# A graph network kernel: a new order in the first edge loop, its first gathers and feature loads begun in the second node pass, and its wait for the node stores moved

**Trace summary.** One profiled execution on the slowest core, in us unless ns is written; L12 is line 12 of the kernel. 1 busy time (PEld: TensorE's weight loads), 2 busy tenths in 40 slices (PEclk: granted clock), 3 DMA queues, 4 the chain that ended last, 5 costly groups with the idle time before them and its releaser, 6 DMA issues. The chain is left out here.

```text
span 2084.7 us, 31013 instructions
## 1 busy us (share of the span) xinstructions
PE 1536.9 (74%) x7718; PEld 993.5 (48%) x7718; DVE 1771.9 (85%) x5369; ACT 1490.7 (72%) x3215; POOL 1283.2 (62%) x1010
## 2 busy tenths in 40 slices
PE   2888888732889896899999964666666677777772
PEld 2777777500556564555555542444444324443432
DVE  6999999698767684999999973788888969999993
ACT  2999999774545465999999963788888845554551
POOL 3766666387888713755555617876666007888887
PEclk9999999955899998999999986999999979999996
DMA  5999999498999955999999956777777433344331
GB/s 163 295 292 287 286 292 287 140 309 252 302 303 309 294 158 154 304 300 306 298 312 306 304 177 147 182 204 193 199 199 196 134 100 101 102 104 109 102 94 41
DMA packets 325714, 450.10 MB, mean 216 GB/s; under 512 B 83614, under 2 KB 247980, under 8 KB 319266
## 3 DMA queue, kind: packets, MB, share of 16 engines
q1 hardware_dynamic: 175952, 295.78, 46.7%
q10 hardware_dynamic: 69586, 90.21, 14.5%
q0 software_dynamic: 80000, 62.14, 12.4%
HBM read 244.71 MB, written 205.20 MB: 216 GB/s over the span
## 5 line engine op out<-in xcount | busy, mean ns | idle before, releaser
L1171 POOL DMA_INDIRECT out_rows<-gram,scai x200 | 290.9, 1455 | 173.0 <-ACT gram L1437 111.3
L434 POOL DMA_INDIRECT mean_d<-gram,scai x200 | 242.1, 1210 | 230.5 <-issue 123.7
L1194 POOL DMA_INDIRECT xa<-mean_d,srci x200 | 246.0, 1230 | 159.7 <-issue 98.9
L408 POOL DMA_INDIRECT bufs<-in_x,srci x200 | 242.2, 1211 | 138.0 <-issue 83.4
L1134 PE MATMUL bank<-bufs,w2s 128*128 128x512 f32 x392 | 215.7, 632 | 34.3 <-DVE bufs L1080 34.0
L614 PE MATMUL bank<-hn 128*128 128x129 f32 x1568 | 192.3, 281 | 55.2 <-ACT hn L579 52.4
L614 PEld LDWEIGHTS bank<-hn 128*128 128x128 f32 x1568 | 182.9, 195 | 66.7 <-ACT hn L579 63.7
L676 POOL DMA_INDIRECT xa<-in_x,dsti x104 | 135.1, 1299 | 60.0 <-issue 31.1
L1141 PEld LDWEIGHTS bank<-ident,bufs 128*128 128x128 f32 x784 | 97.7, 141 | 104.5 <-issue 101.8
L676 POOL DMA_INDIRECT hn<-in_x,dsti x96 | 125.2, 1304 | 34.3 <-issue 33.7
L1080 DVE SCALAR_TENSOR_TENSOR bufs<-bank,bn,bufs 128x512 f32<-128x512 f32 x196 | 144.4, 737 | 0.1
(11 more groups left out here) (257 smaller groups left out, 4560.2 us busy)
## 6 DMA issues: line engine op xcount, KB each, us to landing
mean_d<-bufs ACTq DMA_DIRECT2D x25, 2000.0 KB
xa<-in_x SPq DMA_DIRECT2D x25, 1024.0 KB, 7.0
xa<-in_x SPq DMA_DIRECT2D x50, 512.0 KB, 6.3
xp<-in_x SPq DMA_DIRECT2D x24, 1024.0 KB, 6.9
xp<-in_x SPq DMA_DIRECT2D x48, 512.0 KB, 6.3
out_rows<-xa SPq DMA_DIRECT2D x48, 512.0 KB
out_rows<-xp SPq DMA_DIRECT2D x48, 512.0 KB
hs_d<-bufs SPq DMA_DIRECT2D x50, 250.0 KB, 7.0
```

The costliest lines, as they stand in the source:

```text
L408: nc.gpsimd.indirect_dma_start(dest[k][:, t, :], None, table[:, :], bass.IndirectOffsetOnAxis(ap=index[:, col:col + 1], axis=0)).then_inc( ...
L434: nc.gpsimd.indirect_dma_start(mean_d[:, :], bass.IndirectOffsetOnAxis(ap=scai[:, col:col + 1], axis=0), mean_rows[c % 4][:, t, :], None, ...
L1171: nc.gpsimd.indirect_dma_start(out[:, :], bass.IndirectOffsetOnAxis(ap=scai[:, col:col + 1], axis=0), rows[k][:, t, :], None, bounds_check ...
L1194: nc.gpsimd.indirect_dma_start(ag[c % HF][:, t, :], None, mean_d[:, :], bass.IndirectOffsetOnAxis(ap=srci[:, col:col + 1], axis=0)).then_i ...
```

**Old kernel.**

| what | value |
|---|---|
| time, median of 3 runs | 2099.81 us (2085.03 to 2100.77) |
| the profiled execution | 2086.41 us, span 2084.7 us |
| busy in the span: TensorE | 1536.9 us (74%) |
| VectorE | 1771.9 us (85%) |
| ScalarE | 1490.7 us (72%) |
| GpSimd | 1283.2 us (62%) |
| in 1400 to 1500 us, first edge loop: VectorE, ScalarE, TensorE, GpSimd | 82.62, 83.58, 65.19, 60.99 us of 100 |
| transfers there | 73% of the time of 16 DMA engines, 199 GB/s |
| in 1800 to 1900 us, last edge loop: VectorE, GpSimd | 100.00, 81.98 us of 100 |

**Computes.**

```python
h = maximum(layernorm(x), 0)
# first layer
m = elu(batchnorm(concat(h[src], edge_attr) @ W1 + b1))
agg = segment_sum(m, dst) / maximum(count(dst), 1)
x = x + elu(batchnorm(concat(h, agg) @ W2 + b2))
# second layer
h = maximum(layernorm(x), 0)
q, k, v = h @ Wq.T + bq, h @ Wk.T + bk, h @ Wv.T + bv
s = (q[dst] * k[src]).sum(head) / 4
a = exp(s - segment_max(s, dst)); a = a / (segment_sum(a, dst) + 1e-16)
x = x + segment_sum(a * v[src], dst) @ Wo.T + bo
```

**Patch.** Six edits. (1) GpSimd gathers the means of the first four chunks at the end of its work in the node pass, into `mean_rows` (which the edge loop now uses for the gathered means), and SyncE loads the features of the first two chunks after its last store; both use buffers that are free there. (2) SyncE no longer waits for all stores at the end of the node pass. It waits for those of slots 2 to 7 at the start of the edge loop, and VectorE waits for slots 0 and 1 before it first writes `ob`, which now lies in them. (3) On ScalarE `evacuate` stands first in a turn. (4) On TensorE `project` stands ahead of `back`. (5) In the last edge loop the running maxima lie in one row, so that three of four copies of a carry fall away. (6) There TensorE adds the rows `x1` with one product of 512 columns, ahead of the four others.

```diff
@@ -1014,7 +1014,25 @@
-        g_store = [sem(f"g_store{k}") for k in range(SLOTS)]
+        g_store = [nc.alloc_semaphore(name=f"g_store{k}") for k in range(SLOTS)]
+        HX, HF = 6, 4
+        h_hs, h_ag = ([nc.alloc_semaphore(name=f"h_{n}{k}") for k in range(HF)] for n in ("hs", "ag"))
+        hs = [b[:, 0:CE] for b in buf[12:14] + spare[16:18]]
+
+        def all_stored(eng, slots):
+
+            for k in slots:
+                eng.wait_ge(g_store[k], 16 * ((HALVES + SLOTS - 1 - k) // SLOTS))
+
+        def load_features(eng, c):
+            eng.dma_start(hs[c % HF], whole(hs_d, c)).then_inc(h_hs[c % HF], 16)
+
+        def gather_means(pool, c):
+            for t in range(TE):
+                col = c * TE + t
+                nc.gpsimd.indirect_dma_start(mean_rows[c % HF][:, t, :], None, mean_d[:, :],
+                                             bass.IndirectOffsetOnAxis(ap=srci[:, col:col + 1], axis=0)
+                                             ).then_inc(h_ag[c % HF], 16)
         g_norm, g_relu, g_tr, g_ht, g_y, g_exp, g_cut, g_elu, g_back, g_sum = (
             sem("g_" + n) for n in ("norm", "relu", "tr", "ht", "y", "exp", "cut", "elu", "back", "sum"))
@@ -1054,8 +1072,8 @@
                         sp.wait_ge(m_scat[c % 4], 16 * TE * (c // 4))
                         load_means(sp, c)
                 pipelined(sp, HALVES, [(0, load), (2, load_next_means), (5, keep)])
-                for k in range(SLOTS):
-                    sp.wait_ge(g_store[k], 16 * ((HALVES + SLOTS - 1 - k) // SLOTS))
+                for c in range(2):
+                    load_features(sp, c)
             @block.vector
             def _(dve):
@@ -1093,6 +1111,8 @@
                     put_means(pool, c)
                 for k in range(4):
                     pool.wait_ge(m_scat[k], 16 * TE * in_slot(k))
+                for c in range(HF):
+                    gather_means(pool, c)
             @block.scalar
             def _(act):
@@ -1148,10 +1168,8 @@
         earlier = len(held)
-        HX, HF = 6, 4
         h_xd, h_xs = ([sem(f"h_{n}{k}") for k in range(HX)] for n in ("xd", "xs"))
         h_keep, h_ob = [sem(f"h_keep{k}") for k in range(4)], sem("h_ob")
-        h_hs, h_ag = ([sem(f"h_{n}{k}") for k in range(HF)] for n in ("hs", "ag"))
         h_qst = [sem(f"h_qst{k}") for k in range(2)]
         h_atr, h_at, h_y, h_exs, h_exd, h_elu, h_tr, h_x1 = (
             sem("h_" + n) for n in ("atr", "at", "y", "exs", "exd", "elu", "tr", "x1"))
@@ -1174,10 +1192,11 @@
             return ready, transfers
         with nc.Block() as block:
-            ag, xs, xd = ([tiles(b) for b in q] for q in (spare[0:4], spare[4:10], spare[10:16]))
-            hs = [b[:, 0:CE] for b in spare[16:20]]
+            ag = mean_rows
+            ob, xs, xd = ([tiles(b) for b in q] for q in (spare[0:4], spare[4:10], spare[10:16]))
             nd, ns = ([tiles(b) for b in q] for q in (spare[20:22], spare[22:24]))
-            aT, xes, zs, xed, zd, hT, qo = ([b[:, 0:CE] for b in buf[q:q + 2]] for q in range(0, 14, 2))
+            aT, xes, zs, xed, zd, hT = ([b[:, 0:CE] for b in buf[q:q + 2]] for q in range(0, 12, 2))
+            qo = [b[:, 0:CE] for b in spare[18:20]]
             pA, pX, pZ, pT, pK, pQ = (bank[i] for i in (0, 3, 4, 5, 6, 7))
             pY = bank[1:3]
@@ -1187,16 +1206,14 @@
             @block.gpsimd
             def _(pool):
                 release(earlier)
-                for c in range(ECH):
+                for c in range(HF, ECH):
                     after(pool, h_atr, c, HF)
-                    for t in range(TE):
-                        col = c * TE + t
-                        nc.gpsimd.indirect_dma_start(ag[c % HF][:, t, :], None, mean_d[:, :],
-                                                     bass.IndirectOffsetOnAxis(ap=srci[:, col:col + 1], axis=0)
-                                                     ).then_inc(h_ag[c % HF], 16)
+                    gather_means(pool, c)
             @block.sync
             def _(sp):
+                all_stored(sp, range(2, SLOTS))
+
                 def load_rows(c, k):
                     after(sp, h_ns, c, HX)
                     move_edges(sp, xs[c % HX], edge_rows(xs_d, c), h_xs[c % HX])
@@ -1205,7 +1222,7 @@
                 def keep_rows(c, k):
                     after(sp, h_ob, c)
-                    move_edges(sp, edge_rows(x1_d, c), mean_rows[k], h_keep[k])
+                    move_edges(sp, edge_rows(x1_d, c), ob[k], h_keep[k])
                 pipelined(sp, ECH, [(5, keep_rows), (0, load_rows)])
                 for k in range(4):
                     sp.wait_ge(h_keep[k], 32 * in_slot(k))
@@ -1268,14 +1285,14 @@
                     after(act, h_put, c)
                     act.dma_start(whole(q_d, c), qo[c % 2]).then_inc(h_qst[c % 2], 16)
-                def load_features(c, k):
-                    after(act, h_y, c, HF)
-                    act.dma_start(hs[c % HF], whole(hs_d, c)).then_inc(h_hs[c % HF], 16)
-                for c in range(3):
-                    load_features(c, c)
-                pipelined(act, ECH, [(2, elu_source), (2, elu_target), (10, keep_queries), (5, logs), (8, evacuate),
+                def load_next(c, k):
+                    if c + 3 < ECH:
+                        after(act, h_y, c + 3, HF)
+                        load_features(act, c + 3)
+                load_features(act, 2)
+                pipelined(act, ECH, [(8, evacuate), (2, elu_source), (2, elu_target), (10, keep_queries), (5, logs), 
                                      (6, normalize_source), (5, roots), (0, mean),
-                                     (0, lambda c, k: load_features(c + 3, k), ECH - 3), (9, put)])
+                                     (0, load_next), (9, put)])
                 for r in range(2):
                     act.wait_ge(h_qst[r], 16 * ((ECH + 1 - r) // 2))
@@ -1318,7 +1335,7 @@
                     after(pe, h_ht, c)
                     after(pe, h_put, c, 1)
                     nc.tensor.matmul(pQ[:, 0:CE], wqT[:, :], hT[c % 2], start=True, stop=True).then_inc(h_q, 1)
-                pipelined(pe, ECH, [(3, transpose), (0, mean_back), (7, back), (1, project), (8, queries)])
+                pipelined(pe, ECH, [(3, transpose), (0, mean_back), (1, project), (7, back), (8, queries)])
             @block.vector
             def _(dve):
@@ -1356,7 +1373,9 @@
                     after(dve, h_x1, c)
                     if c >= 4:
                         dve.wait_ge(h_keep[k], 32 * (c // 4))
-                    nc.vector.tensor_tensor(mean_rows[k], xd[c % HX], bom[0:TP, :].unsqueeze(1).to_broadcast([TP, TE, 128]),
+                    if c == 0:
+                        all_stored(dve, range(2))
+                    nc.vector.tensor_tensor(ob[k], xd[c % HX], bom[0:TP, :].unsqueeze(1).to_broadcast([TP, TE, 128]),
                                             ALU.add).then_inc(h_ob, 1)
                 def normalize_target(c, k):
@@ -1384,7 +1403,8 @@
         with nc.Block() as block:
             fin, x1 = mean_rows, [tiles(b) for b in buf[4:8]]
             qs, oo, ee = ([b[:, 0:CE] for b in q] for q in (spare[0:4], spare[4:8], spare[8:12]))
-            mx = [b[:, 0:CE + 1] for b in spare[16:20]]
+            ring = hn[0][:, :, :].rearrange("p t f -> p (t f)")
+            mx = [ring[:, k * CE:k * CE + CE + 1] for k in range(4)]
             dd = [b[:, 0:CE] for b in spare[20:24]]
             kq, wv = ([b[:, 0:CE] for b in spare[q:q + 2]] for q in (12, 14))
             nb, ll, aa = ([b[:, 0:CE] for b in q] for q in (buf[8:10], buf[10:12], buf[0:4]))
@@ -1462,16 +1482,17 @@
                     after(pe, i_attn, c)
                     pe.wait_ge(i_x1[k], loaded(c, k, 2))
                     after(pe, i_out, c, 2)
+                    nc.tensor.matmul(pO[c % 2][0:TP, :].rearrange("p (t f) -> p t f", t=TE), ident[0:TP, 0:TP], x1[k],
+                                     start=True, stop=False)
                     for t in range(TE):
-                        into = pO[c % 2][0:TP, t * 128:(t + 1) * 128]
-                        nc.tensor.matmul(into, aa[k][:, t * TP:(t + 1) * TP], woT[:, :], start=True, stop=False)
-                        last = nc.tensor.matmul(into, ident[0:TP, 0:TP], x1[k][:, t, :], start=False, stop=True)
+                        last = nc.tensor.matmul(pO[c % 2][0:TP, t * 128:(t + 1) * 128], aa[k][:, t * TP:(t + 1) * TP],
+                                                woT[:, :], start=False, stop=t == TE - 1)
                     last.then_inc(i_o, 1)
                 pipelined(pe, ECH, [(6, output), (1, scores), (1, marks), (0, keys), (2, values)])
             @block.vector
             def _(dve):
-                nc.vector.memset(mx[3], 0.0)
+                nc.vector.memset(mx[0][:, 0:1], 0.0)
                 nc.vector.memset(ll[1], 0.0)
                 nc.vector.memset(oo[3], 0.0).then_inc(i_first, 1)
                 dve.wait_ge(i_first, 1)
@@ -1488,9 +1509,10 @@
```

(5 more changed lines are left out.)

**Effect.** The kernel now needs 3.4% less time.

The changed kernel took 2027.87 us (median of 4 runs, 2023.68 to 2035.12) against 2100.29 us before (4 runs, 2085.03 to 2106.72): a ratio of 0.9664, 95% interval 0.9612 to 0.9716, about 72 us less.

The account below looks back on a forecast made before the run. The prediction took vector and scalar engine to share the first edge loop's bound. Savings of 25 + 52 + 3 = 80 us from 2099.8 gave 2020; it predicted 2018 us, 8 times in 10 between 1995 and 2046.

Parts of the forecast that it names:

- the passage: Second node pass to first edge loop: early gathers bring the first addition from 1284.59 to near 1260 us, saving about 25.
- the loop: First edge loop: the new order cuts a chunk from 7.87 to 6.7 us over about 45 chunks, saving 52 us.
- the last loop: Last edge loop: three of four one-column copies fall away on the always busy vector engine, saving an estimated 3 us.
- The loop's new bound: First edge loop: a chunk expected at 6.7 us, a little above the scalar engine's 6.61 us of work.
- counter-case: Extra gathers delay the node pass's end, or transfers keep the loop at 7.87 us: about 2125 us; slower given 0.01.

**Why the forecast of the time held, and where its terms missed.**

The forecast was 2018 us, from 80 us of savings: 25 in the passage from the node pass to the first edge loop, 52 in that loop, 3 in the last one. The kernel took 2027.87 us, 72 us less than the 2100.29 us before, inside the range of 1995 to 2046. Set against a second trace of the unchanged kernel (span 2103.8 us), the changed one (2025.4 us) saves 16.1, 64.9 and -2.6 us in those three parts, 78.4 us together. That this is so close to 80 is in part luck: the passage was put 9 us too high, the loop 13 us too low and the last loop 6 us too high. The terms give 2020 us; for the 2018 no reason was given.

**The main cause is a ring of waits in the first edge loop that the new order opens.** Before, ScalarE's feature load waited for the projection, the projection stood on TensorE behind the transposes of an older chunk, these waited for ScalarE's evacuation, and the evacuation stood behind four activations that come after the feature load. A turn of this ring took 7.87 us a chunk. Its links stand in the waits of the unchanged kernel from 1340 to 1560 us (total us, times, longest): TensorE's transposes (L1314) for the evacuation (L1254), and ScalarE behind its feature load (L1265) for the projection (L1296); VectorE then waits about as long for ScalarE (L1239).

```profile
PE bank L1314 <- ACT store L1254: 40.5, 28, 1.4
DVE ln L1352 <- ACT ln L1239: 37.8, 28, 1.7
ACT bufs L1265 <- PE bank L1296: 35.7, 28, 1.6
```

In the changed kernel a chunk takes 6.49 us and none of these waits is left on ScalarE or VectorE. That this is the order's doing was shown by running the order alone in the kernel before: 6.75 us a chunk and a time ratio of 0.9753 (0.9687 to 0.982), some 38 to 66 us. That it is a ring was shown by undoing each half in the changed kernel: with TensorE's order put back a chunk takes 6.76 us, with ScalarE's put back 6.49, and never 7.87. With the early gathers in place, one of the two edits would have been nearly enough.

**The loop's new bound was named rightly and sized too high.** The forecast took ScalarE's work as the floor, 7.87 - 1.26 = 6.61 us, and said 6.7. The chunk came to 6.49, and that is ScalarE's floor: its instructions follow each other without a gap. The 0.12 us lie in how the wait was read. The profile counts it from the end of the instruction before, the copy of the means:

```profile
1455.26 0.57 ACT L1259 COPY bufs<-bank 128x500 f32<-128x500 f32 x1
```

Without a wait the next instruction starts before that end, 0.45 us after the copy's start in the changed kernel (1446.72 to 1447.17). In the unchanged one it started 1.84 us after it (1457.10), so the wait cost 1.39 us and not 1.26. VectorE is nearly as full, 98.90 us of 100, but ends up waiting for ScalarE: after the last gather a chunk still takes 6.50 us, four times, though VectorE alone then needs 6.35, as the last chunks show, for which ScalarE has less to do. Gathers hold up VectorE's tensor_scalar forms. In the changed kernel that is hidden behind ScalarE; with TensorE's order put back it is 0.4 us a chunk, as one short tensor_scalar takes 606 ns on the mean instead of 172, and VectorE sets the pace at 6.76 us. The Trainium skill, page "SBUF — State Buffer", section "Who interferes with whom", names `tensor_scalar` among the VectorE forms that can, in their two-port modes, block against GpSimd at a port pair that the two share; the 606 against 172 ns agree with that.

**The passage was mis-sized the other way.** The forecast had the first projection near 1256 us, when the stores land, and it came at 1256.81. But it put the first addition only 4 us later, at 1260; it came at 1266.26, because the projection's two products, the activations, the ELU and the transposes lie between, 9.45 us here and 8.77 us before. So 25 us became 16 to 18, by which of the two traces of the unchanged kernel is taken.

**What gives the passage its gain** are the early gathers and feature loads. In the unchanged kernel TensorE's first work in the loop waited for the gathered means:

```profile
1269.69 1.10 PE L1288 MATMUL bank<-ident,xa 125*128 125x125 f32 x4 [32.47 <-DMA xa<-mean_d,srci]
```

So features alone could not have brought it forward. In the changed kernel the means are there, and the projection's last wait, 7.99 us, is for the features. With the wait for all stores put back into the node pass, the first addition comes 31.1 us after the node pass's last product instead of 30.7, and the kernel takes 2027.57 us, the same: the features were issued behind the last stores, whoever waits for those. The trace's packets show it. Of the 256 packets of these two loads, issued by SyncE from 1236.57 us on, 224 had been moved by 1243.92 us, and the last 32 ended between 1254.82 and 1256.87, after the last store packet, which ended at 1254.69. The next two chunks' features, issued on ScalarE's queue at 1245.90 and 1247.04, had all been moved by 1253.29. The Trainium skill, page "DMA: Bandwidth & Descriptors", section "Queues, rings and completion order", says that each DMA engine consumes the descriptors of one ring in order; the 32 packets that came after the stores of their own queue agree with it.

**The forecast's counter-case did not come.** Sixteen more gathers at the node pass's end did not hold it back: from its first projection to its last product on TensorE it took 420.0 us in the changed kernel, and 422.4 and 415.2 us in the two traces of the unchanged one. Nor do the transfers bound the loop: they fill 81% of the engines' time at 236 GB/s, against 73% at 199.

**The last loop seemed to take 20 us back, and does not.** Its length was 401.2 us in the first trace of the unchanged kernel and 421.7 in the changed one, but 419.1 in a second trace of the unchanged kernel and 423.1 with the order alone, where its code is as before. The first trace was of an unusually short execution (2086.41 us, against a median of 2106.15 over ten later runs). What varies is how long VectorE holds up GpSimd's scatters: 5 of 200 took over 2.2 us there, 22 to 28 in the other six traces with four scatters a chunk; all 200 together took 290.9 us there and 309.5 to 314.1 in the others, whose last loops took 419.1 to 423.5. The scatters end this loop: from VectorE's last instruction to the end of the span it is 34.5 us in the first trace and 48.3 to 48.6 in those six. With one scatter in four left out it is 28.4 us and the loop takes 395.6, though 35 of the 150 scatters took over 2.2 us: GpSimd then has room to catch up. ScalarE's wait for their landing falls from 83.3 to 6.7 us with it, but is not the price itself; it is 26.2 us in the second trace of the unchanged kernel, whose loop is as long. No run took away the hold-ups alone, so that they make the difference between 401 and 420 us is read from these sums.

**The forecast's 3 us for the copies of a column cannot be seen in the time.** On VectorE a chunk of the changed kernel takes 7.15 us with such a copy and 7.09 without, which makes an estimated 2.3 us for the 38 copies that are gone; but the scatters end the loop. TensorE's one product for the rows `x1` was not tried apart.

**What to carry to other kernels.**

When two engines each wait about as long as the other in every turn of a loop, follow the waits until they close: a ring through fixed orders is opened by moving one step on one engine, and the next bound is then the work of the busiest engine plus what others hold it up for. Add that work up from start to start: a wait that a profile counts from the end of the instruction before it can be too short, here 1.26 us for 1.39. For a stage's start, add the chain from the last transfer to the first useful result, not only the transfer. And where one trace gives the base of a sum, compare its own time with the median first: a part of it may be an exception.

**What was not expected of the hardware.**

GpSimd's indirect transfers and VectorE fall into a phase, and a small shift decides what it costs. In the changed kernel's last loop a scatter takes 1.19 us free, but up to 3.78 us when it begins under VectorE instructions that read two tiles of SBUF. One that began 0.22 us after the start of such an instruction took 1.5 us through many chunks, 2.6 us from 1705.72 us on and 3.77 us from 1791.02 on, at the same phase to some hundredths. This fits a scatter that at the end of each such instruction either goes on or loses to VectorE's next one; what decides it was not found.

The Trainium skill, page "SBUF — State Buffer", section "Who interferes with whom", says that a VectorE instruction with two SBUF inputs contends with a GpSimd instruction that reads SBUF; the section "SBUF: two separate sides" says that whichever starts first has the shared pair for the whole instruction and the other fully blocks. The trace agrees with the blocking, but the 3.78 us scatter outlasted three such instructions in a row, so the end of the first did not free it.

ScalarE's records grow when nothing holds the engine up. An activation that took 0.76 us in the unchanged kernel reads 1.10 us at 1442 us and 1.30 us at 1552 us in the changed one, each time with 0.66 or 0.67 us to the next start. A busy share near 100 then says little; the distance of the starts tells what the work costs.
